# Attention's scores and row maxima on one ring of seven PSUM banks, reductions over two banks, output transposes after the weighing

## The chip, the cores and the metric

The kernel runs on one core of a Trainium2 chip. The metric is the device time of one launch in microseconds (us), as the median of the runs. The profile is one execution on that core.

## What is computed

A two-layer block on 2048 tokens of width 256: a residual layer that adds a depooled context scan, a residual layer with a gated LoRA product, cross attention of 16 heads over 3649 keys (1601 of the context and 2048 of the tokens), and a mixture of experts in which each token goes through two of eight low-rank feed-forward networks. The change touches the attention alone:

```
qkv = (x @ w_qkv.T).reshape(B, N, 3, H, D).transpose(2, 0, 3, 1, 4)
k = jnp.concatenate([extra_k, k], axis=2)
v = jnp.concatenate([extra_v, v], axis=2)
attn = jnp.einsum('bhnd,bhmd->bhnm', q * scale, k).astype(jnp.float32)
attn = jax.nn.softmax(attn, axis=-1).astype(dtype)
out = jnp.einsum('bhnm,bhmd->bhnd', attn, v)
out = out.transpose(0, 2, 1, 3).reshape(B, N, C)
return out @ w_proj.T + b_proj
```

with 16 heads of dimension 16, and scale 1/4.

## The kernel before, in words

Attention runs in 16 blocks. A block is one group of 4 heads by 512 queries, and has 29 steps; a step is one tile of 128 keys (the last has 65). Two things are computed of every block, one block apart.

- **Maxima**, one block ahead. For each of 4 tiles of 128 queries, 4 heads and 8 chunks of up to 512 keys, TensorE multiplies queries by keys into one PSUM bank of 128x512 (`maxima` of the tensor queue, line 1373; the 65 keys left over of four tiles share a bank, line 1370), and VectorE reduces the bank to one column (`maxima` of the vector queue, line 1074; the left-over ones line 1072). That is 116 banks a block, 4 a step. At step 22 (`NEGATE`) VectorE takes the maximum over the chunks and negates it (lines 1083, 1088, 1092), at step 24 (`TURN`) TensorE turns the result (`turn_maxima`, line 1382), ScalarE copies it (`keep_turned`, line 676) and a DMA puts it as two more rows under the queries, so that the score comes out with its maximum subtracted.
- **Scores**: 4 matmuls a step (`scores`, line 1398), one for each head, into a bank each; ScalarE's exponential of a bank (line 704) writes PX; `weigh` (line 1411) multiplies PX by V into `pv_ps`, one step behind, 4 heads side by side. After the last step ScalarE copies `pv_ps` (`evacuate`, line 683), TensorE transposes it at step 2 of the next block (`turn_out`, line 1420), ScalarE copies that (`take_out`, line 690) and VectorE divides by the sums at step 5 (`normalise_out`, lines 1105 and 1106).

Each engine runs its queue in the order in which it is written; semaphores hold the engines together: `mx_mm` and `mx_red` count matmuls and reductions of the maxima, `qk_mm` and `exp_done` those of the scores, `pv_mm` the weighings. One bank of the eight is `pv_ps`. Four (`mx_ps`) are a ring for the maxima and, once a block each, for the turned maxima and the transposed output: a matmul waits until the slot 4 places before it in the ring is read. Three (`sc_ps`) are a ring for the scores: a score waits for the exponential of the score three before it. From step 4 of the last block on (`S_WIDER`), where no maxima are left, scores use all seven. TensorE's order within a step is written out at the end of its queue: 5 maxima go with an even step and 3 with an odd one, an odd step's last score is behind the weighing, and the weighing of step kt-1 ends step kt. Before block 0 there are 36 steps (7 of "block" -2, 29 of "block" -1) with maxima alone.

Heads 0 and 2 (and the maxima with even n) lie in rows 0 to 63 of TensorE's array, heads 1 and 3 in rows 64 to 127.

Of the kernel before, what the change touches and what calls it, by code (L numbers as in the profile page):

```python
# [44 lines left out]
E, RK, FF = 8, 64, 1024  # L45
NF = FF // P
# [26 lines left out]
def build(nc, a, out):  # L73
# [14 lines left out]
    with ctx:  # L88
# [196 lines left out]
        def first_m(kt):  # L285

            return 4 * kt + kt % 2 * (kt < KT)

        def m_op(i, kt, k):

            n = 4 * LEAD + first_m(kt) + k
            return i + 1 + n // OPS, n % OPS

        def m_count(kt):
            return first_m(kt + 1) - first_m(kt)
# [4 lines left out]
        ring = []  # L300
        for i in range(-2, BLOCKS):
            for kt in range(NEGATE if i == -2 else 0, KT):
                for k in range(m_count(kt)):
                    ahead, n = m_op(i, kt, k)
                    if 0 <= ahead < BLOCKS:
                        ring.append(("m", ahead, n))
                    if k == 0 and kt == 2 and i >= 1:
                        ring.append(("out", i - 1, 0))
                if kt == TURN and 0 <= i + 1 < BLOCKS:
                    ring.append(("turn", i + 1, 0))  # L310
        ring.append(("out", BLOCKS - 1, 0))
        place = {slot: n for n, slot in enumerate(ring)}
        M_BANKS = [mx_ps[0][:, 0, :], mx_ps[0][:, 1, :], mx_ps[1][:, 0, :], mx_ps[1][:, 1, :]]

        def ring_bank(slot):
            return M_BANKS[place[slot] % 4]
# [14 lines left out]
        S_OPS = BLOCKS * KT * G  # L331
        S_WIDER = ((BLOCKS - 1) * KT + 4) * G
        S_BANKS = [*M_BANKS, *(b[:, :] for b in sc_ps)]

        def score_slot(n):
            return (n - S_WIDER) % len(S_BANKS) if n >= S_WIDER else 4 + n % SB

        score_bank, score_after, held = {}, {}, {}
        for n in range(S_OPS):
            slot = score_slot(n)  # L340
            score_bank[n] = S_BANKS[slot]
# [1272 lines left out]
```

## Time and profile before

| what | value |
|---|---|
| median of 3 runs | 1652.58 us (1650.52, 1652.58, 1659.85) |
| profiled execution, its own time | 1655.11 us |
| its span | 1653.2 us |
| TensorE busy | 1553.8 us, 94% |
| VectorE busy | 1362.8 us, 82% |
| ScalarE busy | 1117.5 us, 68% |
| reductions of 128x512 (line 1074) | 1792, 1105.7 us, 681 ns each |
| exponentials (line 704) | 1798, 931.8 us, 604 ns each |
| chain that ended last, by engine | PE 75%, DVE 14%, ACT 7% |

PE is TensorE's matmul and PEld its weight load, DVE is VectorE, ACT is ScalarE, and mx_ps, sc_ps and pv_ps are the banks. Maxima alone run from 177.6 us of the span on, the first score is at 263.4, the last reduction of a block's maxima at 1376.3 and the last weighing at 1457.6. A block lasts 75.3 us. The duration of an instruction's record is longer than the distance between two that follow each other without a wait.

### The profile page before, as it was taken

How to read it: one execution, taken by the hardware profiler on the slowest of the kernel's cores; microseconds unless marked ns; L12 is line 12 of the kernel's file. 1: busy time of each engine (PE TensorE's matmuls, PEld its weight loads, DVE VectorE, ACT ScalarE, POOL GpSimd, SP SyncE). 2: the span in 40 equal slices, each digit the busy share in tenths (PEclk: the TensorE clock that was granted, in tenths of full speed). 3: DMA queues.
4: the chain of work that ended last, by engine and by line, in shares of the span. 5: the costliest groups of instructions: out<-in, count | busy, mean ns of one | idle time of the engine just before them, and what ended most of it. 6: DMA issues, size and time to landing. Idle time of an engine off the chain costs nothing.

```text
span 1653.2 us, 27352 instructions
## 1 busy us (share of the span) xinstructions
PE 1553.8 (94%) x10267; PEld 779.9 (47%) x10267; DVE 1362.8 (82%) x2669; ACT 1117.5 (68%) x2203; POOL 148.1 (9%) x182
## 2 busy tenths in 40 slices
PE   4799999999999999999999999999999999878993
PEld 3679544444444444444444444444444443247882
DVE  6776898999999999999999999999999993133554
ACT  3344004878888888888888888888888888954431
POOL 0500440000000000000000000000000000005652
PEclk9879656999999999999999999999999999999997
DMA  6423403000000110000003000000610000002225
GB/s 191 145 64 122 141 1 82 1 11 1 11 11 1 40 40 11 1 11 1 11 2 79 11 1 11 1 11 1 135 30 11 1 1 2 1 26 90 84 75 181
DMA packets 51753, 68.17 MB, mean 41 GB/s; under 512 B 21207, under 2 KB 32478, under 8 KB 51614
## 3 DMA queue, kind: packets, MB, share of 16 engines
q1 hardware_dynamic: 44444, 53.06, 11.1%
q0 software_dynamic: 5536, 12.35, 2.4%
q8 instruction: 82, 1.34, 0.4%
q10 hardware_dynamic: 1642, 1.01, 0.3%
q14 instruction: 49, 0.40, 0.1%
HBM read 43.26 MB, written 22.87 MB: 40 GB/s over the span
## 4 chain that ended last, share of the span: by engine, by line
PE 75%; DVE 14%; ACT 7%; issue 2%; DMA 1%; POOL 0%; SPq 0%; ACTq 0%; DVEq 0%; POOLq 0%
PE pv_ps L1411 25%; PE sc_ps L1398 18%; PE mx_ps L1373 16%; DVE mp L1074 8%; PE mx_ps L1222 7%; ACT PX L704 6%; PE sc_ps L1222 4%; PE pv_ps L1222 1%; PE mx_ps L1370 1%; PE mx_ps L1382 1%; PE sc_ps L1497 1%; PE mx_ps L1420 1%; PE sc_ps L1248 0%; PE mx_ps L1398 0%; DVE X L1209 0%
## 5 line engine op out<-in xcount | busy, mean ns | idle before, releaser
L1074 DVE TENSOR_REDUCE mp<-mx_ps 128x1 f32<-128x512 f32 x1792 | 1105.7, 681 | 51.9 <-PE mx_ps L1373 46.5
L704 ACT ACTIVATE PX<-sc_ps 128x512 f32<-128x512 f32 x1798 | 931.8, 604 | 217.8 <-PE sc_ps L1398 217.0
L1398 PE MATMUL sc_ps<-QS,KB 50*128 50x512 f32 x1798 | 590.0, 435 | 3.6 <-ACT PX L704 1.2
L1373 PE MATMUL mx_ps<-KB,QS 48*128 48x512 f32 x1792 | 572.7, 476 | 11.6 <-ACT raw L690 7.6
L1411 PE MATMUL pv_ps<-PX,Vg 128*32 128x512 f32 (+1 forms) x3712 | 499.0, 607 | 6.6 <-ACT PX L704 6.5
L1398 PEld LDWEIGHTS sc_ps<-QS,KB 50*128 50x128 f32 x1798 | 274.3, 184 | 289.9 <-ACT PX L704 273.2
L1373 PEld LDWEIGHTS mx_ps<-KB,QS 48*128 48x128 f32 x1792 | 278.5, 193 | 264.0 <-DVE mp L1074 197.5
L1411 PEld LDWEIGHTS pv_ps<-PX,Vg 128*32 128x32 f32 (+1 forms) x3712 | 75.7, 108 | 144.5 <-issue 98.6
L532 POOL COPY Vg<-V 128x256 f32<-128x256 f32 (+1 forms) x32 | 11.7, 377 | 934.9 <-PE pv_ps L1411 934.9
L741 ACT ACTIVATE GE<-mx_ps 128x1024 f32<-128x1024 f32 x39 | 37.9, 1024 | 46.1 <-PE mx_ps L1222 46.1
L552 POOL DMA_INDIRECT XG<-xn_d,slot_tok x39 | 38.0, 974 | 333.8 <-DMA xn_d<-xn 322.2
L676 ACT ACTIVATE mrow<-mx_ps 8x512 f32<-8x512 f32 x16 | 9.4, 586 | 80.1 <-PE mx_ps L1382 78.8
L1370 PEld LDWEIGHTS mx_ps<-KB,QS 48*128 48x128 f32 x256 | 35.5, 199 | 32.9 <-DVE mp L1074 30.0
L558 POOL DMA_INDIRECT y_d<-YS,slot_row x39 | 42.4, 1087 | 43.4 <-DVE YS L1187 37.3
L1105 DVE RECIPROCAL rcp<-raw 128x16 f32<-128x16 f32 x16 | 3.9, 243 | 51.1 <-ACT raw L690 51.1
L1370 PE MATMUL mx_ps<-KB,QS 48*128 48x66 f32 x256 | 39.8, 283 | 1.4 <-DVE mp L1074 0.6
L1222 PE MATMUL mx_ps<-UT,W 64*128 64x128 f32 x624 | 40.2, 278 | 0.0
L1222 PEld LDWEIGHTS mx_ps<-UT,W 64*128 64x128 f32 x624 | 36.4, 188 | 6.2 <-DVE UT L1170 5.3
L1222 PE MATMUL sc_ps<-GE,W 128*64 128x128 f32 x624 | 38.5, 276 | 0.0
L1170 DVE COPY UT<-sc_ps 128x256 f32<-128x256 f32 (+1 forms) x20 | 8.4, 418 | 34.2 <-PE sc_ps L1222 34.2
L734 ACT ACTIVATE XT<-sc_ps 128x512 f32<-128x512 f32 (+1 forms) x20 | 11.7, 587 | 34.7 <-PE sc_ps L1497 34.7
L1222 PEld LDWEIGHTS sc_ps<-GE,W 128*64 128x64 f32 x624 | 33.6, 137 | 2.6 <-issue 0.3
(215 smaller groups left out, 995.4 us busy)
## 6 DMA issues: line engine op xcount, KB each, us to landing
KB<-k_parts SPq DMA_DIRECT2D x56, 128.0 KB, 2.9
k_parts<-PB SPq DMA_DIRECT2D x8, 512.0 KB, 4.3
q_parts<-PB SPq DMA_DIRECT2D x8, 512.0 KB, 5.2
QS<-q_parts SPq DMA_DIRECT2D x32, 128.0 KB, 2.5
KB<-k_parts SPq DMA_DIRECT2D x56, 64.0 KB, 3.2
k_parts<-CP SPq DMA_DIRECT2D x2, 1664.0 KB, 8.5
X<-in_x SPq DMA_DIRECT2D x1, 2048.0 KB, 14.6
QS<-q_parts SPq DMA_DIRECT2D x32, 64.0 KB, 2.3
```

Source lines behind the costliest of these rows:

```text
L552: pool.indirect_dma_start(out=XG[j % XR][:, :], out_offset=None, in_=xn_d[:, :], in_offset=bass.IndirectOffsetOnAxis(ap=slot_tok[:, j:j + ...
L558: pool.indirect_dma_start(out=y_d[:, :], out_offset=bass.IndirectOffsetOnAxis(ap=slot_row[:, j:j + 1], axis=0), in_=YS[j % YR // 2][:, j % ...
L704: act.activation(PX[(KT * i + kt) % PR][0:r, h, :], score_bank[n][0:r, :], ACT.Exp, scale=D ** -0.5).then_inc(exp_done, 1)
L741: act.activation(GE[j % 4][:, :, :], mx_ps[j % 2][:, :, :], ACT.Gelu).then_inc(gelu_done, 1)
L1074: v.reduce_max(mp[:, 4 * t + q, c:c + 1], bank, AX).then_inc(mx_red, 1)
L1222: return pe.matmul(o, l, r, start=start, stop=stop)
L1370: ins = pe.matmul(bank[:, 66 * tt:66 * tt + 66], QS[qb][row, j, tt * P:(tt + 1) * P].bitcast(F32R), KB[g % 2][row, j, c * CH:KCOLS].bitcas ...
L1373: ins = pe.matmul(bank, QS[qb][row, j, t * P:(t + 1) * P].bitcast(F32R), KB[g % 2][row, j, c * CH:c * CH + CH].bitcast(F32R), start=True, ...
L1382: ins = pe.matmul(ring_bank(slot)[0:2 * MR * PAIRS, t * P:(t + 1) * P], mst[:, t, :, :, :].rearrange("p s r j -> p (s r j)"), ident, start ...
L1398: pe.matmul(score_bank[n][0:r, :], KB[g % 2][row, j, kt * P:kt * P + r].bitcast(F32R), QS[qb][row, j, :].bitcast(F32R), start=True, stop=T ...
L1411: ins = pe.matmul(pv_ps[32 * h:32 * h + 32, :], Vg[0:r, kt, h, :], PX[(KT * i + kt) % PR][0:r, h, :], start=kt == 0, stop=kt == KT - 1)
L1420: ins = pe.transpose(ring_bank(slot)[:, t * P:(t + 1) * P], oT[:, t * P:(t + 1) * P], ident)
```

## The change

The seven banks besides `pv_ps` become one tensor, `ring_ps`, and one ring. A plan made while the program is built gives each use (a maximum's matmul, a score, the turned maxima, the transposed output) the bank that was given out longest ago, and two maxima that are reduced together the two neighbouring banks of which the later given is oldest. A use waits for what read its bank last.

VectorE reduces two banks in one instruction (`paired_maxima`) for 6 of every 8 maxima. Each step has 4 maxima now. Steps alternate over the whole run of blocks (29 is odd, so the parity of a step in its block flips from block to block): in an even one TensorE issues maxima 0 and 1, scores 0 and 1, maxima 2 and 3, score 2; in an odd one maximum 0, score 3 of the step before, scores 0 and 1, maxima 2 and 3, maximum 1, scores 2 and 3. Then comes the weighing of the step before, and only then, at steps 2 and 24, the output's transposes or the turned maxima. The turned maxima are four transposes in place of four matmuls by the identity. The scores' wider ring of the last block goes away, being the rule throughout.

```diff
+RB = 7
-        sc_ps = [ctx.enter_context(nc.psum_tensor(f"sc_ps{i}", [P, 512], F32)) for i in range(SB)]
         pv_ps = ctx.enter_context(nc.psum_tensor("pv_ps", [P, 512], F32))
-        mx_ps = [ctx.enter_context(nc.psum_tensor(f"mx_ps{i}", [P, 2, 512], F32)) for i in range(2)]
+        ring_ps = ctx.enter_context(nc.psum_tensor("ring_ps", [P, RB, 512], F32))
+        mx_ps = [ring_ps[:, 0:2, :], ring_ps[:, 2:4, :]]
+        sc_ps = [ring_ps[:, 4 + i, :] for i in range(3)]
...
+        def take(slot, bank):
+
+            user_before[slot] = used_by.get(bank)
+            used_by[bank] = slot
+            bank_of[slot] = bank
+            oldest.remove(bank)
+            oldest.append(bank)
...
+            if len(ks) == 2:
+                low = min(range(RB - 1), key=lambda b: max(oldest.index(b), oldest.index(b + 1)))
+                banks = [low, low + 1]
...
         def wait_ring(pe, slot):
 
-            at = place[slot] - 4
-            if at < 0:
+            if user_before[slot] is None:
                 return
-            kind, i, n = ring[at]
+            kind, i, n = user_before[slot]
             if kind == "m":
-                pe.wait_ge(mx_red, i * OPS + n + 1)
+                pe.wait_ge(mx_red, red_at[i, n])
+            elif kind == "s":
+                pe.wait_ge(exp_done, i + 1)
...
+            def paired_maxima(i, n):
+
+                c, t, j = SPANS[n // 2]
+                v.wait_ge(mx_mm, mm_at[i, n + 1])
+                both = both_banks(i, n)
...
+                else:
+                    v.reduce_max(mp[:, 4 * t:4 * t + 4, c].rearrange("p (s j) -> p j s", s=2)[:, j], both, AX).then_inc(mx_red, 1)
...
-                    ins = pe.matmul(ring_bank(slot)[0:2 * MR * PAIRS, t * P:(t + 1) * P], mst[:, t, :, :, :].rearrange("p s r j -> p (s r j)"), ident,
-                                    start=True, stop=True)
+                    ins = pe.transpose(ring_bank(slot)[0:2 * MR * PAIRS, t * P:(t + 1) * P], mst[:, t, :, :, :].rearrange("p s r j -> p (s r j)"), ident)
...
                 for kt in range(NEGATE if i == -2 else 0, KT):
-                    maxima_of(kt, 0, 1)
+                    if i < 0:
+                        maxima_of(kt, 0, 1, 2, 3)
+                    elif (i * KT + kt) % 2 == 0:
+                        maxima_of(kt, 0, 1)
+                        scores_of(kt, 0, 1)
+                        maxima_of(kt, 2, 3)
+                        scores_of(kt, 2)
+                    else:
+                        maxima_of(kt, 0)
+                        scores_of(kt - 1, 3)
+                        scores_of(kt, 0, 1)
+                        maxima_of(kt, 2, 3, 1)
+                        scores_of(kt, 2, 3)
+                    weigh_last(kt)
                     if kt == 2 and i >= 1:
                         turn_out(i - 1)
-                    if kt % 2 == 0:
-                        scores_of(kt, 0)
-                        maxima_of(kt, 1, m_count(kt) - 1)
-                        scores_of(kt, 1, 2)
-                        maxima_of(kt, m_count(kt) - 1, m_count(kt))
-                        scores_of(kt, 3)
-                    else:
-                        maxima_of(kt, 1, 3)
-                        scores_of(kt, 0, 1, 2)
                     if kt == TURN and 0 <= i + 1 < BLOCKS:
                         turn_maxima(i + 1)
-                    weigh_last(kt)
-                    if kt % 2:
-                        scores_of(kt, 3)
```

TensorE's queue in the middle of a block, before: an even step from the score that the odd step left to its weighing, then an odd step (1373 maxima, 1398 scores, 1411 weighing; a bracket names the semaphores that a row waits for).

```order
L1398 MATMUL sc_ps<-QS,KB 128x512 [waits exp_done]
L1373 MATMUL mx_ps<-KB,QS 128x512 [waits mx_red]
L1398 MATMUL sc_ps<-QS,KB 128x512 [waits exp_done]
L1373 MATMUL mx_ps<-KB,QS 128x512 [waits mx_red] x3
L1398 MATMUL sc_ps<-QS,KB 128x512 [waits exp_done] x2
L1373 MATMUL mx_ps<-KB,QS 128x512 [waits mx_red]
L1398 MATMUL sc_ps<-QS,KB 128x512 [waits exp_done]
L1411 MATMUL pv_ps<-PX,Vg 32x512 [waits exp_done]
L1411 MATMUL pv_ps<-PX,Vg 32x512 x3
L1373 MATMUL mx_ps<-KB,QS 128x512 [waits mx_red] x3
L1398 MATMUL sc_ps<-QS,KB 128x512 [waits exp_done] x3
L1411 MATMUL pv_ps<-PX,Vg 32x512 [waits exp_done]
```

The same queue now, an odd step and then the even one down to its maxima 2 and 3 (1426 maxima, 1446 scores, 1459 weighing).

```order
L1426 MATMUL ring_ps<-KB,QS 128x512 [waits mx_red]
L1446 MATMUL ring_ps<-QS,KB 128x512 [waits mx_red]
L1446 MATMUL ring_ps<-QS,KB 128x512 [waits exp_done] x2
L1426 MATMUL ring_ps<-KB,QS 128x512 [waits mx_red] x2
L1426 MATMUL ring_ps<-KB,QS 128x512 [waits exp_done]
L1446 MATMUL ring_ps<-QS,KB 128x512 [waits mx_red]
L1446 MATMUL ring_ps<-QS,KB 128x512 [waits exp_done]
L1459 MATMUL pv_ps<-PX,Vg 32x512 [waits exp_done]
L1459 MATMUL pv_ps<-PX,Vg 32x512 x3
L1426 MATMUL ring_ps<-KB,QS 128x512 [waits exp_done] x2
L1446 MATMUL ring_ps<-QS,KB 128x512 [waits mx_red] x2
L1426 MATMUL ring_ps<-KB,QS 128x512 [waits exp_done] x2
```

The sixth row is the odd step's score 2: it waits for a reduction now (by the plan's ring that of the odd step's own maximum 0, the first row), where every score waited for exponentials before. The even step ends with its score 2, which waits for a reduction of the step before, and the weighing. No score stands right behind a weighing any more without a maximum beside it.

VectorE's queue from step 22 on of one block, before (1083, 1088 and 1092 are the negated maxima).

```order
L1074 TENSOR_REDUCE mp<-mx_ps 128x1 [waits mx_mm] x50
L1083 TENSOR_REDUCE mm<-mp 128x16 [waits mx_red]
L1074 TENSOR_REDUCE mp<-mx_ps 128x1 [waits mx_mm,dve]
L1088 TENSOR_SCALAR mst<-mm 128x8x2 [waits mrow_mm]
L1074 TENSOR_REDUCE mp<-mx_ps 128x1 [waits mx_mm]
L1092 SCALAR_TENSOR_TENSOR mst<-mm,mst 128x8x2 [waits dve]
L1074 TENSOR_REDUCE mp<-mx_ps 128x1 [waits mx_mm] x30
```

And now, of a block whose step 22 is an odd one (1103 one bank, 1114 two).

```order
L1114 TENSOR_REDUCE mp<-ring_ps 128x2 [waits mx_mm] x2
L1123 TENSOR_REDUCE mm<-mp 128x16 [waits mx_red]
L1103 TENSOR_REDUCE mp<-ring_ps 128x1 [waits mx_mm,dve]
L1128 TENSOR_SCALAR mst<-mm 128x8x2 [waits mrow_mm]
L1114 TENSOR_REDUCE mp<-ring_ps 128x2 [waits mx_mm]
L1132 SCALAR_TENSOR_TENSOR mst<-mm,mst 128x8x2 [waits dve]
L1103 TENSOR_REDUCE mp<-ring_ps 128x1 [waits mx_mm]
L1114 TENSOR_REDUCE mp<-ring_ps 128x2 [waits mx_mm] x2
```

Two steps are now five reductions, three of two banks and two of one.

## Rows read from the trace of the kernel before

**Rows 1.** Windows (busy time of each engine): maxima alone, and scores alone

```profile
177.60:266.20 88.60, 87.70 (x176) 44.26 (x175) 87.51 (x151) 1.64 (x3) 34.94 (x41) 0.50 0.13 39
...
1376.30:1457.60 81.30, 73.08 (x457) 22.44 (x453) 8.48 (x24) 75.65 (x150) 0.00 (x0) 1.00 0.00 1
```

**Rows 2.** Waits from 400 to 1200 us: in total, times, longest

```profile
PEld sc_ps L1398 <- ACT PX L704: 176.5, 349, 0.8
...
PEld mx_ps L1373 <- DVE mp L1074: 126.0, 202, 0.8
DVE mp L1074 <- PE mx_ps L1373: 31.7, 66, 0.8
```

**Rows 3.** Timeline, two steps in mid-block: start, length, instruction [idle before]

```profile
821.88 1.06 PE L1411 MATMUL pv_ps<-PX,Vg 128*32 128x512 f32 x8
822.87 0.74 PE L1373 MATMUL mx_ps<-KB,QS 48*128 48x512 f32 x3
823.22 0.63 PE L1398 MATMUL sc_ps<-QS,KB 50*128 50x512 f32 x3
823.74 4.12 ACT L704 ACTIVATE PX<-sc_ps 128x512 f32<-128x512 f32 x8 [0.87 <-PE sc_ps L1398]
823.78 1.06 PE L1411 MATMUL pv_ps<-PX,Vg 128*32 128x512 f32 x8
824.77 0.49 PE L1398 MATMUL sc_ps<-QS,KB 50*128 50x512 f32 x1
...
826.44 0.49 PE L1398 MATMUL sc_ps<-QS,KB 50*128 50x512 f32 x1
826.86 1.07 PE L1411 MATMUL pv_ps<-PX,Vg 128*32 128x512 f32 x8
```

**Rows 4.** Groups by form, 400 to 1200 us, line 1074 and 1072

```profile
L1074 DVE TENSOR_REDUCE mp<-mx_ps 128x1 f32<-128x512 f32 x1189 | 735.0, 681 | 35.5 <-PE mx_ps L1373 31.7
...
L1072 DVE TENSOR_REDUCE mp<-mx_ps 128x4 f32<-128x260 f32 x44 | 18.6, 423 | 6.3 <-PE mx_ps L1370 6.3
```

**Rows 5.** Page, costliest groups: ScalarE over two banks, in the mixture of experts

```profile
L741 ACT ACTIVATE GE<-mx_ps 128x1024 f32<-128x1024 f32 x39 | 37.9, 1024 | 46.1 <-PE mx_ps L1222 46.1
```

**Rows 6.** Timeline: a first matmul after a weighing, and its reduction

```profile
802.53 0.72 PE L1373 MATMUL mx_ps<-KB,QS 48*128 48x512 f32 x3
...
803.06 5.00 DVE L1074 TENSOR_REDUCE mp<-mx_ps 128x1 f32<-128x512 f32 x8 [0.52 <-PE mx_ps L1373]
```

**Rows 7.** Timeline: VectorE without waits, and a weight load that it releases

```profile
807.98 0.24 DVE L1105 RECIPROCAL rcp<-raw 128x16 f32<-128x16 f32 x1
...
808.60 3.67 DVE L1074 TENSOR_REDUCE mp<-mx_ps 128x1 f32<-128x512 f32 x6
...
810.53 0.18 PEld L1373 LDWEIGHTS mx_ps<-KB,QS 48*128 48x128 f32 x1 [0.35 <-DVE mp L1074]
```

**Rows 8.** Timeline, VectorE at step 22: the maximum over the chunks

```profile
699.66 0.29 DVE L1083 TENSOR_REDUCE mm<-mp 128x16 f32<-128x128 f32 x1
699.98 0.69 DVE L1074 TENSOR_REDUCE mp<-mx_ps 128x1 f32<-128x512 f32 x1
```

**Rows 9.** Timeline: turned maxima and their copy; output's transposes, the wait after, the next block's

```profile
480.42 0.93 PE L1382 MATMUL mx_ps<-cst,mst 128*8 128x128 f32 x7
...
481.49 0.59 ACT L676 ACTIVATE mrow<-mx_ps 8x512 f32<-8x512 f32 x1
...
798.89 0.66 PE L1420 MATMUL mx_ps<-cst,oT 128*128 128x128 f32 x4
...
801.11 0.47 PE L1373 MATMUL mx_ps<-KB,QS 48*128 48x512 f32 x1 [0.61 <-ACT raw L690]
...
874.18 0.66 PE L1420 MATMUL mx_ps<-cst,oT 128*128 128x128 f32 x4
```

**Rows 10.** Timeline, last block: weighings two steps apart

```profile
1426.25 1.06 PE L1411 MATMUL pv_ps<-PX,Vg 128*32 128x512 f32 x8 [0.22 <-ACT PX L704]
...
1430.39 1.07 PE L1411 MATMUL pv_ps<-PX,Vg 128*32 128x512 f32 x8 [0.22 <-ACT PX L704]
```

More of the change, by code:

```diff
@@ new lines, in take, with plan_maxima @@
+        def take(slot, bank):
[4 more added lines that the diff above has]
+            oldest.append(bank)
+        def plan_maxima(i, kt, *ks):
+            ahead = m_op(i, kt, ks[0])[0]
+            if not 0 <= ahead < BLOCKS:
+                return
+            at = len(set(red_at.values())) + 1
+            banks = [oldest[0]]
+            if len(ks) == 2:
+                low = min(range(RB - 1), key=lambda b: max(oldest.index(b), oldest.index(b + 1)))
+                banks = [low, low + 1]
+            for k, bank in zip(ks, banks):
+                n = m_op(i, kt, k)[1]
+                take(("m", ahead, n), bank)
+                mm_at[ahead, n] = len(mm_at) + 1
+                red_at[ahead, n] = at
@@ L301, in build, with plan_scores @@
+        def plan_scores(i, kt, *heads):
+            for h in heads:
+                if i >= 0:
+                    take(("s", (i * KT + kt) * G + h, 0), oldest[0])
         for i in range(-2, BLOCKS):
             for kt in range(NEGATE if i == -2 else 0, KT):
[L303 to L308, printed above, removed]
+                if i < 0:
+                    plan_maxima(i, kt, 0, 1)
+                    plan_maxima(i, kt, 2, 3)
+                elif (i * KT + kt) % 2 == 0:
+                    plan_maxima(i, kt, 0, 1)
+                    plan_scores(i, kt, 0, 1)
+                    plan_maxima(i, kt, 2, 3)
+                    plan_scores(i, kt, 2)
+                else:
+                    plan_maxima(i, kt, 0)
+                    plan_scores(i, kt - 1, 3)
+                    plan_scores(i, kt, 0, 1)
+                    plan_maxima(i, kt, 2, 3)
+                    plan_maxima(i, kt, 1)
+                    plan_scores(i, kt, 2, 3)
+                if kt == 2 and i >= 1:
+                    take(("out", i - 1, 0), oldest[0])
@@ L309, in build @@
                 if kt == TURN and 0 <= i + 1 < BLOCKS:
[L310 to L313, printed above, removed]
+                    take(("turn", i + 1, 0), oldest[0])
+        take(("out", BLOCKS - 1, 0), oldest[0])
         def ring_bank(slot):
-            return M_BANKS[place[slot] % 4]
+            return ring_ps[:, bank_of[slot], :]
@@ L329, in wait_ring, with score_bank @@
                 pe.wait_ge(mrow_ready, i + 1)
[L331 to L341, printed above, removed]
-            score_after[n] = held.get(slot)
-            held[slot] = n
+        def score_bank(n):
+            return ring_bank(("s", n, 0))
         def pair(i):
@@ L1081, in first @@
                 def first():
-                    v.wait_ge(mx_red, (i + 1) * OPS)
+                    v.wait_ge(mx_red, max(red_at[i, n] for n in range(OPS)))
                     link(v.reduce_max(mm[:, :, :, :].rearrange("p t s j -> p (t s j)"), mp[:, :, :], AX))
@@ L1429, in _, with maxima_of @@
                     pe.wait_ge(ones_in, 32 * min(i // NQ + 1, 2))
-                def maxima_of(kt, first, last):
-                    for k in range(first, last):
+                def maxima_of(kt, *ks):
+                    for k in ks:
                         ahead, n = m_op(i, kt, k)
@@ L1439, in scores_of @@
                         if i >= 0:
-                            scores(i, kt, h)
+                            scores(*divmod(i * KT + kt, KT), h)
                 def weigh_last(kt):
```

63 lines of the change are left out of this document (39 added, 24 removed).

## The prediction

> **What bounds the kernel now.** I read the busy shares first, and they mislead: TensorE and VectorE are both nearly full all through attention, so either could be the bound. The waits of the middle blocks say more [rows 2]: the largest is TensorE's for ScalarE before a score (176.5 us of 800), the next TensorE's for VectorE before a maximum (126.0), while VectorE waits for TensorE 31.7 us only. Then the timeline of two steps [rows 3]. They repeat every 826.86 - 821.88 = 4.98 us, and the period is one closed chain: weighing to first matmul 0.99 (821.88 to 822.87); three pairs of matmuls to the next weighing 0.91; that weighing 0.99; then from 824.77, where the odd step's last score is issued, to 826.44, where the even step's last score may start; and 0.42 from a lone matmul to the weighing. The 1.67 us in between are the ring of three score banks: issue to exponential 0.53 (823.22 to 823.74), that exponential's slot 0.49, the next one's 0.59, and 0.05 until TensorE sees it. Sum 0.99 + 0.91 + 0.99 + 1.67 + 0.42 = 4.98. So the three-bank score ring sets the pace.
>
> VectorE is close behind. Six reductions without a wait take 3.67 us [rows 7], five distances and a record of 0.68: 0.598 each. Eight are 4.78 of the 4.98.
>
> **The pair's price.** A record is 681 ns for 512 elements and 423 for 260 [rows 4], so 1.02 ns an element, or 1.04 if a few of the 423 are waiting; with 1.04 the record of two banks is 1.21 and its distance 1.13. Three pairs and two singles are 3 x 1.13 + 2 x 0.598 = 4.59 us, 0.065 less for each pair. No row shows VectorE over two banks. Bounds: twice a single, 1.196, if it starts anew at the second bank, and below, 1.06, if the distance held nothing but 1024 elements at 1.04. ScalarE's row over two banks, 1024 ns against 604 for one, shows no new start there [rows 5], so I take 1.13.
>
> The Trainium skill (Perfetto Trace Analysis, Optimizing Scalar/DVE Operations) gives about 125 ns of overhead for a VectorE instruction on PSUM. By that a pair would save 125 ns, not the 65 of the rows, and its distance would be 1.07.
>
> **The new loop.** I walk two steps with the rows' distances, time 0 at the even step's first matmul: a matmul first after a weighing is ready for its reader 0.53 later (802.53 to 803.06, [rows 6]), one behind others 0.43; a first pair in different rows of the array takes 0.34, later pairs 0.235; a read that ends frees TensorE 0.05 later (a reduction ends at 808.60 + 2 x 0.598 + 0.68 = 810.48, the load comes at 810.53 [rows 7]). Call the even step's pairs A and B, the odd step's reductions C (single), D (pair), F (single).
>
> - A: reduction from 0.53, B from 1.67, C from 2.80 to 3.48.
> - TensorE is at the weighing at 1.13 and through at 2.12; C's matmul is ready at 2.66, before VectorE wants it.
> - Scores 0 and 1 of the odd step at 2.46; D waits for B's banks until 2.94, and reduces from 3.47; F to 5.20.
> - Score 2 reuses C's bank: 3.48 + 0.05 = 3.53. The queue alone would let it go at 3.28, beside F's matmul. Score 3 goes with it, the weighing is at 3.53 + 0.42 = 3.95 and the next even step at **4.95**.
>
> The exponentials are off this path: the weighing needs none younger than a whole weighing. So the score ring's chain is gone, and what is late next is a chain through VectorE: A, B, C, score 2, weighing, A. VectorE idles 0.28 before A. Per block 14.5 x 4.95 = 71.8 us.
>
> In the walk a pair holds both banks to its end, which costs D's matmul 0.24 us (2.94 for 2.70); only 0.07 of it reaches VectorE, in a place with 0.28 to spare, and score 2 waits for C whatever D does. A rule of the Trainium skill speaks against pairs (same page and section): where an engine isn't saturated but causes bubbles elsewhere, breaking up instructions lets work complete sooner. It is rival 5.
>
> **Once a block.** A block lasts 75.3 us now (798.89 to 874.18, [rows 9]), against 14.5 x 4.98 = 72.3. Of the new one:
> - Output's transposes: 4 at 0.11, some 0.49 with the first [rows 9], behind the weighing. They go straight into the loop before A: 0.39 (the matmul behind them is ready in 0.43, not 0.53). Before C there is a slack of 0.14: 0.24. The 0.61 us wait for the copy [rows 9] goes, since the bank is asked for seven uses on. Mean 0.31.
> - Turned maxima: as transposes 4 in place of 8 matmul records at 0.11 [rows 9], the same 0.39 before A. Before C, ScalarE's copy of 0.59 also holds the next exponentials, and the score that needs one: 0.40. With their bank's next user 0.46 and 0.40; mean 0.43.
> - Normalising takes VectorE 0.62 (807.98 to 808.60, [rows 7]): all of it between B and C, 0.34 before A, where 0.28 is idle. Mean 0.48.
> - The maximum over the chunks: 0.32 from its start to the next reduction's (699.66 to 699.98, [rows 8]), and some 0.12 before it, in which it waits for the reduction ahead of it to end, so 0.44; with the two short steps behind it 0.31 or 0.44. Mean 0.38.
> - Left-over keys: 4 small matmuls in place of one, 0.15 in all.
> - ScalarE's copy of `pv_ps` at a block's edge is done before the weighing that wants it: 0. Block loads are issued as far ahead as before, on SP and POOL: 0.
>
> Sum 1.75; a block 71.8 + 1.75 = 73.6, a gain of 1.7. From 263.4 to 1376.3 us are 14.8 blocks: **25 us**. Bounds of the once-a-block sum: 1.0, if the idle before A takes more of it, and 3.0.
>
> **Before and after the blocks.** With maxima alone VectorE is busy 87.5 of 88.6 us [rows 1], so 72 pairs give 72 x 0.065 = **4.7 us** (0 to 9). With scores alone, 81.3 us for 36 steps, ScalarE is busy 75.7 [rows 1]. Eleven of the steps still had three banks, and the last block's pairs of steps take 1430.39 - 1426.25 = 4.14 [rows 10]. With seven banks from the start, and the odd step's last score ahead of the weighing, ScalarE's eight exponentials and one wait of 0.2 make 4.07; 18 x 4.07 + 3.5 for copies and turns is 76.8: **4.5 us** (2 to 6). The rest of the kernel has the same instructions: 0.
>
> **Sum.** 25 + 4.7 + 4.5 = 34 us off the profiled execution's 1655.1: **1621 us**. That execution is 2.5 us above the median of the three runs, 1652.6, which I leave as scatter. Against the median it is 1.9% faster. About 0.5%, 8 us, is what a measurement tells from no change.
>
> **Rivals.**
> 1. *The read of two banks costs as much as two reads* (1.196). Each period has two pairs in the loop, so 0.13 x 14.5 x 14.8 = 28 us and 4.7 come back: 1654. For it: no row of VectorE across banks. Against: rows 4 and 5. Chance 0.12.
> 2. *Slower: the read costs more than two reads.* Beyond 1.196 the loop through A and B pays double: at 1.28 the period is 5.25, 0.27 us above today's, and the time 1621 + 0.15 x 2 x 214 + 11 = 1696; at 1.22, 1666. It decides from 1.20 on. Nothing in the rows speaks for it but that the output is two columns. Chance 0.05.
> 3. *The turns still stall the ring*: ScalarE copies between exponentials, and the score and the pair that want its banks come at once. Once a block 3.0 for 1.75: 1640. For it: today's 0.61 us wait; against: seven banks. Chance 0.14.
> 4. *Less overhead than I take*: the lower bound of 1.06 for a pair. The period is 4.81 and the time 1621 - 0.14 x 214 - 5 = 1586. Against: 0.598 for 512 elements. Chance 0.10. The 125 ns of the Trainium skill (above) come close to this.
> 5. *Slower: the banks that pairs hold longer stop TensorE on its path.* If D's 0.24 lay on the loop, every period would pay it: 1621 + 0.24 x 214 = 1672. It decides where D's release comes after C's, which in the walk is 0.59 later (2.94 against 3.53). Chance 0.04. The rule on breaking up instructions (above) would have it so.
>
> **Chances and range.** My forecast has 0.55, with a range of its own of 1608 to 1636. Faster by over 0.5% (below 1644): forecast, 3 and 4, 0.79. Within 0.5%: rival 1, 0.12. Slower: rivals 2 and 5, 0.09. The range of 8 in 10 leaves out rivals 4, 2 and 5, holds rival 1, and below the forecast's own it reaches for a pair of 1.09: 1598 to 1654.
>
> **What would show it.** Period of two steps 4.95 in mid-block, with VectorE idle 0.28 once in it, waiting for TensorE; score 2 of the odd step released by a single reduction; the wait of scores for ScalarE nearly gone; records of the pairs 1.21 us; a block of 73.6; scores alone 77 us. Wrong if the pair's record is 1.28 or more, or if the period is bound by exponentials again.

## The result and the profile after

The changed kernel takes **1640.39 us** (median of 6 runs, 1639.17 to 1643.07) and the kernel before 1656.21 (6 runs beside them, 1650.05 to 1664.05): a ratio of 0.991, interval 0.988 to 0.993. It is faster, and by 0.9%, where the forecast had 1.9% and 1621 us. The profiled execution took 1639.17 us. Its page, of the kernel after (busy time of the engines, the chain that ended last, the costliest groups):

```profile
PE 1491.5 (91%) x10203; PEld 705.2 (43%) x10203; DVE 1325.5 (81%) x1955; ACT 1118.7 (68%) x2203; POOL 147.8 (9%) x182
...
PE 55%; DVE 38%; ACT 4%; issue 2%; DMA 1%; POOL 0%; SPq 0%; DVEq 0%; POOLq 0%; ACTq 0%
...
L735 ACT ACTIVATE PX<-ring_ps 128x512 f32<-128x512 f32 (+1 forms) x1856 | 960.3, 604 | 197.3 <-PE ring_ps L1446 193.1
L1114 DVE TENSOR_REDUCE mp<-ring_ps 128x2 f32<-128x1024 f32 x698 | 830.5, 1220 | 68.3 <-PE ring_ps L1426 58.0
```

VectorE has moved into the chain that ended last (38%, for 14% before), chiefly with the pairs of line 1114, as a loop through VectorE would have it. The waits of 400 to 1200 us, after, which answer to [rows 2]:

```profile
PEld ring_ps L1426 <- DVE mp L1114: 127.0, 189, 0.9
...
PEld ring_ps L1426 <- ACT PX L735: 74.0, 93, 0.8
...
PEld ring_ps L1446 <- DVE mp L1103: 46.6, 138, 0.9
```

The largest wait of before, a score's for ScalarE (176.5 us), is not among the leading ones now. In its place scores wait for a single reduction (line 1103), 138 times. Here are two steps in mid-block, after (timeline: start, length, instruction, idle before), which answer to [rows 3]:

```profile
820.41 0.50 PE L1426 MATMUL ring_ps<-KB,QS 48*128 48x512 f32 x2
...
820.98 2.36 DVE L1114 TENSOR_REDUCE mp<-ring_ps 128x2 f32<-128x1024 f32 x2
...
821.53 1.06 PE L1459 MATMUL pv_ps<-PX,Vg 128*32 128x512 f32 x8
...
823.25 0.68 DVE L1103 TENSOR_REDUCE mp<-ring_ps 128x1 f32<-128x512 f32 x1
...
823.99 0.50 PE L1446 MATMUL ring_ps<-QS,KB 50*128 50x512 f32 x2
824.02 1.23 DVE L1114 TENSOR_REDUCE mp<-ring_ps 128x2 f32<-128x1024 f32 x1
824.42 0.16 PEld L1459 LDWEIGHTS pv_ps<-PX,Vg 128*32 128x32 f32 x8 [0.25 <-ACT PX L735]
...
825.42 0.50 PE L1426 MATMUL ring_ps<-KB,QS 48*128 48x512 f32 x2
```

Read as the prediction's loop, from A's first matmul: A's reduction starts at 0.57 (820.98). A and B follow each other, and C starts at 2.84 and ends at 3.52 (823.25 + 0.68 = 823.93). Score 2 goes 0.06 later, with score 3 in the same row (x2), and the weighing at 4.01 (824.42). The next even step comes at 5.01 (825.42), and over other undisturbed pairs of steps of this trace the period is 5.00. The order of events is the one of the walk; the period of before was 4.98.

By stages of the two profiled executions (us of the span; the windows after, with the engines' busy time, PEclk being the granted clock of TensorE, are below):

| stage | before | after | change | forecast |
|---|---|---|---|---|
| to the first reduction | 177.6 | 177.4 | -0.2 | 0 |
| first reduction to first score (maxima alone) | 85.75 | 79.55 | -6.2 | -4.7 |
| first score to last reduction (blocks) | 1112.95 | 1104.2 | -8.7 | -25 |
| last reduction to last weighing (scores alone) | 81.3 | 77.0 | -4.3 | -4.5 |
| the rest | 195.6 | 199.1 | +3.5 | 0 |

```profile
177.40:256.90 79.50, 56.62 (x160) 23.63 (x157) 79.42 (x74) 0.59 (x1) 34.93 (x41) 0.50 0.14 42
256.90:1361.20 1104.30, 1069.00 (x7132) 407.10 (x7129) 1021.13 (x1142) 906.44 (x1754) 9.10 (x24) 1.00 0.08 20
1361.20:1438.20 77.00, 67.93 (x448) 20.26 (x448) 8.51 (x24) 74.26 (x149) 0.00 (x0) 1.00 0.01 1
1438.20:1637.40 199.20, 160.00 (x1712) 137.53 (x1704) 98.04 (x232) 67.14 (x99) 80.38 (x78) 0.90 0.28 95
```

The miss is in the second window: 16 of the 25 us did not come. There the granted clock is full (1.00) and VectorE is busy for 92% of the time. The 0.5 in the first window is the lower of TensorE's two levels (1.2 GHz), as in [rows 1]. The difference of the two spans, 15.9 us, is the sum of the changes in the table.

### The profile page after: what moved, and what is told of

Same layout as the page of the kernel before. It is cut to its first block, busy times and chain, and to the rows that moved or that the text cites. A ratio compares the mean times of both kernels' runs of the same rounds, so it can differ in the third digit from the quotient of the medians.

```text
span 1637.4 us, 26504 instructions
## 1 busy us (share of the span) xinstructions
PE 1491.5 (91%) x10203; PEld 705.2 (43%) x10203; DVE 1325.5 (81%) x1955; ACT 1118.7 (68%) x2203; POOL 147.8 (9%) x182
## 4 chain that ended last, share of the span: by engine, by line
PE 55%; DVE 38%; ACT 4%; issue 2%; DMA 1%; POOL 0%; SPq 0%; DVEq 0%; POOLq 0%; ACTq 0%
DVE mp L1114 30%; PE pv_ps L1459 16%; PE ring_ps L1426 14%; PE ring_ps L1275 12%; PE ring_ps L1446 7%; DVE mp L1103 2%; ACT PX L735 2%; PE pv_ps L1275 1%; PE ring_ps L1423 1%; PE ring_ps L1546 1%; PE ring_ps L1468 1%; PE ring_ps L1435 0%; PE ring_ps L1301 0%; DMA attn<-y_d 0%; DVE attn L1146 0%
## 5 line engine op out<-in xcount | busy, mean ns | idle before, releaser
L735 ACT ACTIVATE PX<-ring_ps 128x512 f32<-128x512 f32 (+1 forms) x1856 | 960.3, 604 | 197.3 <-PE ring_ps L1446 193.1
L1114 DVE TENSOR_REDUCE mp<-ring_ps 128x2 f32<-128x1024 f32 x698 | 830.5, 1220 | 68.3 <-PE ring_ps L1426 58.0
L1426 PE MATMUL ring_ps<-KB,QS 48*128 48x512 f32 x1792 | 497.9, 480 | 51.9 <-DVE mp L1114 33.2
L1446 PE MATMUL ring_ps<-QS,KB 50*128 50x512 f32 (+1 forms) x1856 | 478.5, 434 | 7.0 <-DVE mp L1103 5.6
L1426 PEld LDWEIGHTS ring_ps<-KB,QS 48*128 48x128 f32 x1792 | 206.0, 192 | 498.1 <-DVE mp L1114 211.9
L1103 DVE TENSOR_REDUCE mp<-ring_ps 128x1 f32<-128x512 f32 x396 | 269.7, 681 | 9.9 <-PE ring_ps L1426 9.7
L1446 PEld LDWEIGHTS ring_ps<-QS,KB 50*128 50x128 f32 (+1 forms) x1856 | 206.2, 184 | 104.3 <-DVE mp L1103 65.1
L770 ACT ACTIVATE GE<-ring_ps 128x1024 f32<-128x1024 f32 x39 | 37.9, 1024 | 48.2 <-PE ring_ps L1275 48.2
L704 ACT ACTIVATE mrow<-ring_ps 8x512 f32<-8x512 f32 x16 | 9.4, 588 | 77.7 <-PE ring_ps L1435 77.7
L586 POOL DMA_INDIRECT y_d<-YS,slot_row x39 | 42.4, 1088 | 45.6 <-DVE YS L1240 39.5
L1275 PE MATMUL ring_ps<-UT,W 64*128 64x128 f32 x624 | 41.2, 283 | 0.0
L1423 PEld LDWEIGHTS ring_ps<-KB,QS 48*128 48x128 f32 x256 | 28.1, 199 | 27.6 <-DVE mp L1114 14.3
L1275 PE MATMUL ring_ps<-GE,W 128*64 128x128 f32 x624 | 38.5, 276 | 0.0
```

Source lines behind the costliest of these rows:

```text
L586: pool.indirect_dma_start(out=y_d[:, :], out_offset=bass.IndirectOffsetOnAxis(ap=slot_row[:, j:j + 1], axis=0), in_=YS[j % YR // 2][:, j % ...
L735: act.activation(PX[(KT * i + kt) % PR][0:r, h, :], score_bank(n)[0:r, :], ACT.Exp, scale=D ** -0.5).then_inc(exp_done, 1)
L770: act.activation(GE[j % 4][:, :, :], mx_ps[j % 2][:, :, :], ACT.Gelu).then_inc(gelu_done, 1)
L1103: v.reduce_max(mp[:, 4 * t + q, c:c + 1], bank, AX).then_inc(mx_red, 1)
L1114: v.reduce_max(mp[:, 4 * t:4 * t + 4, c].rearrange("p (s j) -> p j s", s=2)[:, j], both, AX).then_inc(mx_red, 1)
L1275: return pe.matmul(o, l, r, start=start, stop=stop)
```

## Experiments

Names as in the prediction: A and B are the even step's pairs, C, D (pair) and F the odd step's reductions. The kernel before measured 1654.99, 1654.72, 1655.31 and 1655.14 us beside these runs, for 1656.21 beside the change's own runs. The change itself was not run again, so the experiments are held against its 1640 us, and a difference of 3 us, which is what medians of the kernel before differ by (1652.58 to 1656.21), means nothing. Intervals are of the ratio to the kernel before.

### Which chain bounds which kernel

**Half of the exponentials, before.** ScalarE takes 256 of 512 columns from the fourth step on; the rest of the weights is left out.

```diff
-act.activation(PX[(KT * i + kt) % PR][0:r, h, :], score_bank[n][0:r, :], ACT.Exp,
+w = QB if KT * i + kt < PR else QB // 2
+act.activation(PX[(KT * i + kt) % PR][0:r, h, 0:w], score_bank[n][0:r, 0:w], ACT.Exp,
```

> The kernel before, but ScalarE's exponentials take only the first 256 of the 512 columns of a score bank (the rest of the weights keeps the values of the first three steps): half of the exponentials is left out. If the kernel before is bound by the ring of three score banks, as the prediction says, the two exponentials in its chain (0.49 and 0.59 us) shrink by some 0.21 each, the period of two steps falls from 4.98 to where VectorE's eight reductions bind, 4.8 or a little over, and the time falls by some 30 us, to about 1620 to 1625; the wait of scores for ScalarE nearly goes. Rival: VectorE or TensorE set the pace before, and the exponentials only seemed to: no change, within 5 us of 1655.

Measured: 1612.48 (1609.79 to 1612.67), ratio 0.974 (0.971 to 0.976), 43 us less. The two steps take 4.78 (weighings 2.76 and 2.02 apart), which is eight reductions at 0.598, and TensorE's wait for VectorE is now its largest (waits of this kernel, 400 to 1200 us; the first row is ScalarE, idle now):

```profile
ACT PX L705 <- PE sc_ps L1399: 354.6, 436, 1.6
PEld mx_ps L1374 <- DVE mp L1075: 170.9, 404, 0.8
PEld sc_ps L1399 <- ACT PX L705: 137.3, 186, 0.8
```

So the exponentials did set the pace of the kernel before, and VectorE stood 0.20 us behind, as the prediction read it. Of the 43 us 35.5 lie in the blocks (1077.4 us from the first score to the last reduction for 1112.9, or 0.17 a period) and 9.6 in the stage with scores alone, 71.7 us for 81.3; the other stages took 2.3 us more. The expectation had the scores' wait for ScalarE nearly gone; it fell only from 176.5 to 137.3 us, though it no longer sets the pace.

**Half of the exponentials, after.** The same edit on the change.

> The change, with the same half of the exponentials left out. If no exponential lies in the new loop (A, B, C, score 2, weighing), the period of two steps stays 5.00; only the stage with scores alone, in which ScalarE is the bound, gets shorter (77 us to some 73), and a few tenths of a us a block where ScalarE's copies push the exponentials: 1630 to 1638. Rival: exponentials still set the pace of the change, which then gains as much as the kernel before: 1610 or less.

Measured: 1627.65 (1625.77 to 1628.91), ratio 0.983 (0.981 to 0.986). The blocks last 1104.9 us from first score to last reduction, for 1104.2, and the period is 5.00. Of the 12.7 us against the change 9.7 lie in the scores-alone stage, 67.3 us for 77.0, where I had expected 73. The rest lies in stages that the edit does not touch (194.5 us behind the last weighing for 199.1). No exponential is in the new loop.

**C halved, and F halved.** The reduction's columns go from 512 to 256; half of such chunks is left out of the maxima. VectorE is spared the same 0.27 us a period in both.

```diff
-                            maxima(ahead, n)
+                            maxima(ahead, n, CH // 2)
```
```diff
-                            maxima(ahead, n + 1)
+                            maxima(ahead, n + 1, CH // 2)
```

> The change, with reduction C (the odd step's single one ahead of the pair) over 256 of the 512 columns; a half of every such chunk is left out of the maxima. It saves VectorE 0.27 us in each period of two steps. If the loop A, B, C, score 2, weighing is what binds, all of it is gained: period 5.00 to 4.73, and 1640 - 0.27 x 214 = 1582, with some left over for what comes next in line: 1582 to 1595. Rival (TensorE binds, or the exponentials): no change, 1640.

> The change, with reduction F (the odd step's single one behind the pair, last of the two steps) over 256 of the 512 columns: VectorE saves the same 0.27 us in a period as with half of C, but F lies behind the point at which score 2 is released, so it is in no loop if A's reduction already finds VectorE idle. By the loop: no change, 1636 to 1642, and VectorE's idle time before A grows from 0.3 to 0.55. Rival, VectorE's sum of work binds: as with half of C, some 1585 to 1600.

Measured: F halved 1639.50 (1636.48 to 1640.80), ratio 0.990 (0.987 to 0.992), no change. C halved 1614.31 (1610.41 to 1617.99), ratio 0.975 (0.971 to 0.978), 26 us less. The same work taken off VectorE is worth nothing behind score 2's release and 26 us ahead of it. That shows that C's end is on the path and what VectorE does behind it is not, which is the loop A, B, C, score 2. But 26 is not 57: a second limit was near. The two steps with C halved (timeline):

```profile
820.93 0.50 PE L1426 MATMUL ring_ps<-KB,QS 48*128 48x512 f32 x2
...
821.50 2.36 DVE L1114 TENSOR_REDUCE mp<-ring_ps 128x2 f32<-128x1024 f32 x2
...
823.77 0.41 DVE L1103 TENSOR_REDUCE mp<-ring_ps 128x1 f32<-128x256 f32 x1
...
824.00 0.50 PE L1426 MATMUL ring_ps<-KB,QS 48*128 48x512 f32 x2 [0.22 <-DVE mp L1114]
...
824.53 1.23 DVE L1114 TENSOR_REDUCE mp<-ring_ps 128x2 f32<-128x1024 f32 x1 [0.35 <-PE ring_ps L1426]
...
824.89 0.16 PEld L1459 LDWEIGHTS pv_ps<-PX,Vg 128*32 128x32 f32 x8 [0.36 <-ACT PX L735]
...
825.88 0.50 PE L1426 MATMUL ring_ps<-KB,QS 48*128 48x512 f32 x2
```

D's matmuls wait for B's pair to release both of its banks (823.86, they go at 824.00). From there D, F and two scores take 0.89 to the weighing, and 0.99 more to A. That is 0.57 + 2.36 + 0.14 + 0.89 + 0.99 = 4.95. In most periods of the same run D's matmul goes 0.05 behind the release, and the period is 4.87; in others it is up to 4.97 (806.03 to 811.00). So under the loop through C (5.00) lies one through B and D, of rival 5's kind, only 0.03 to 0.13 lower. That second loop is read from this trace; no run takes it away.

**Score 3 ahead of C's matmul.** Since all banks are taken seven uses back, this hands C's bank to the step's last score, not to the last but one.

```diff
-                        maxima_of(kt, 0)
                         scores_of(kt - 1, 3)
+                        maxima_of(kt, 0)
                         scores_of(kt, 0, 1)
```

(the same in the list that gives out the banks)

> The change, with the odd step's first two uses swapped: score 3 of the step before ahead of C's matmul. All banks are still taken seven uses back, so score 2 of the odd step now gets score 3's bank (its exponential ends at about 3.2 of the period) and the step's last score gets C's (free at 3.53). The loop through C then ends 0.3 before the weighing and not 0.42: 5.00 - 0.1 = 4.90 by C's release alone. With C halved the run showed a second loop just below, through A, B, B's release, D's matmul and 0.88 to the weighing, at 4.87 or 4.95 of a period. So the period should fall from 5.00 to 4.90 to 4.95, a gain of 0.05 to 0.10 x 214 = 11 to 21 us: 1619 to 1630. Rival: the last-but-one score waits for the exponential instead, and nothing is gained, 1640; or C's matmul, now behind score 3, comes too late for VectorE (ready at 2.78, wanted at 2.93).

Measured: 1637.37 (1634.88 to 1640.67), ratio 0.989 (0.987 to 0.992): not to be told from the change, and the period is 5.00 still (timeline, that kernel):

```profile
822.76 0.68 DVE L1103 TENSOR_REDUCE mp<-ring_ps 128x1 f32<-128x512 f32 x1
...
822.99 0.50 PE L1426 MATMUL ring_ps<-KB,QS 48*128 48x512 f32 x2 [0.23 <-DVE mp L1114]
...
823.56 0.43 PE L1446 MATMUL ring_ps<-QS,KB 50*128 50x512 f32 x1
823.92 0.16 PEld L1459 LDWEIGHTS pv_ps<-PX,Vg 128*32 128x32 f32 x8 [0.25 <-ACT PX L735]
```

C ends at 823.44 (822.76 + 0.68), and the weighing comes 0.48 later, where the change has 0.49 (823.93 to 824.42). I had counted on the path from C's bank to the weighing being 0.12 shorter when the last score takes that bank. In the change the last score goes beside the last but one, in one row of the timeline, so it adds next to nothing to the path, and there was nothing to save. Here the last score goes 0.57 behind D's first matmul (822.99 to 823.56), as it does with C halved (824.00 to 824.57), so in this period it stands behind D rather than behind C.

### The pairs

**A and B as two reductions each**, banks and order as in the change.

```diff
-                            paired_maxima(ahead, n)
+                            if i < 0:
+                                paired_maxima(ahead, n)
+                            else:
+                                maxima(ahead, n)
+                                maxima(ahead, n + 1)
```

(and the same for n + 2)

> The change with the even step's two pairs A and B reduced by one instruction a bank, on the same banks; pairs D stay. Loop theory: C comes 2 x 0.065 later, less the 0.04 by which A may start earlier, and all of it is in the period: 0.09 to 0.13 x 214 = 19 to 28 us more, 1660 to 1668. Rival (banks held to a pair's end cost more than a pair saves): less than 1640 us.

**D as two reductions.**

```diff
-                            paired_maxima(ahead, n + 2)
+                            maxima(ahead, n + 2)
+                            maxima(ahead, n + 3)
```

> The change with the odd step's pair D reduced by one instruction a bank. Loop theory: D and F are followed by 0.28 us of idle VectorE, so 0.065 more there costs nothing: 1640 us within 3, the idle time before A shorter by 0.06. Rival (VectorE's busy time sets the pace): 0.065 x 214 = 14 us more, 1654.

Measured: A and B split 1660.16 (1655.97 to 1666.74), ratio 1.004 (1.001 to 1.006), with a period of 5.09. D split 1637.13 (1634.53 to 1640.23), ratio 0.989 (0.986 to 0.993), with a period of 5.00. The even step with A and B split (timeline, that kernel; line 1434 are maxima's matmuls):

```profile
820.22 0.50 PE L1434 MATMUL ring_ps<-KB,QS 48*128 48x512 f32 x2
...
820.75 3.08 DVE L1103 TENSOR_REDUCE mp<-ring_ps 128x1 f32<-128x512 f32 x5 [0.28 <-PE ring_ps L1434]
...
822.90 1.12 PE L1434 MATMUL ring_ps<-KB,QS 48*128 48x512 f32 x3
```

The first reduction starts 0.53 behind its matmul, where the pair starts at 0.57: a pair waits for the second of two matmuls. Splitting two pairs costs 2 x 0.065 and gives these 0.04 back, which is the 0.09. The pair saves what it was priced at, in the loop only, and outside it nothing. Since B's banks come free one by one, D's first matmul goes 2.68 into the period here (822.90) and not 3.07 as in the change (823.48), and the kernel is slower all the same. Without the pairs in the loop the change would be slower than the kernel before.

### The order and the banks

**One ring of seven with before's order**, single reductions.

```diff
-        place = {slot: n for n, slot in enumerate(ring)}
-        M_BANKS = [mx_ps[0][:, 0, :], mx_ps[0][:, 1, :], mx_ps[1][:, 0, :], mx_ps[1][:, 1, :]]
+        BANKS7 = [mx_ps[0][:, 0, :], mx_ps[0][:, 1, :], mx_ps[1][:, 0, :], mx_ps[1][:, 1, :], *(b[:, :] for b in sc_ps)]
```

> The kernel before with one thing changed: its maxima and scores take banks from one ring of seven, oldest first; single reductions and order of the work as before. If the three-bank score ring set the 4.98 us of two steps, VectorE's 8 x 0.598 is next: period near 4.82, 0.16 x 214 = 34 us less than before, about 1620 to 1630 us, so the ring alone is worth more than the whole change. Rival (VectorE was the bound already, or the order of the steps): within 5 us of before.

Measured: 1673.40 (1668.34 to 1677.97), ratio 1.011 (1.006 to 1.015), period 5.13. A miss. Seven pooled banks are worse than four and three here (timeline, that kernel; line 1408 are scores, 1387 maxima):

```profile
826.38 0.50 PE L1408 MATMUL mx_ps<-QS,KB 50*128 50x512 f32 x1
...
826.92 1.08 ACT L718 ACTIVATE PX<-mx_ps 128x512 f32<-128x512 f32 x2
...
827.57 0.18 PEld L1408 LDWEIGHTS mx_ps<-QS,KB 50*128 50x128 f32 x1 [0.41 <-ACT PX L718]
...
828.06 0.50 PE L1408 MATMUL mx_ps<-QS,KB 50*128 50x512 f32 x1
...
828.49 0.16 PEld L1421 LDWEIGHTS pv_ps<-PX,Vg 128*32 128x32 f32 x8 [0.25 <-ACT PX L718]
```

The step that begins at 826.38 has ten uses of seven banks before its weighing. The eighth waits for the exponential of the first, and the tenth (828.06) for one more exponential. It is the chain of before over again, and this even step lasts 3.10 us from weighing to weighing (825.39 to 828.49), for 3.08 before. What is longer is the odd step, 2.03 for 1.90: by the bank list its last score now takes the bank of the even step's last maximum and waits for VectorE. No run isolates that part.

**The odd step's scores 2 and 3 behind the weighing.**

```diff
+                        if i or kt:
+                            scores_of(kt - 1, 2, 3)
                         maxima_of(kt, 0, 1)
...
-                        scores_of(kt, 2, 3)
```

> The change with scores 2 and 3 of an odd step issued behind the weighing. Loop theory (A, B, C, score 2, weighing, A holds the period at 5.00 us): that chain is cut, since the weighing no longer stands behind a score that waits for reduction C. Next late is weighing, scores 2 and 3, their exponentials, weighing: 0.53 + 0.48 + 0.60 + 0.05 = 1.67, 0.99, then the odd step's 1.2 and 0.99, so a period near 4.85 and a time near 1640 - 0.15 x 214 = 1608 us. Rival (VectorE or TensorE's own work sets the pace, not the wait of score 2): period 5.00 as before, 1640 us.

Measured: 1730.06 (1725.26 to 1742.25), ratio 1.047 (1.042 to 1.053), a miss; the period is 5.31 (3.10 and 2.21). The loop through C is gone, but the even step now has nine uses. In the timeline its scores go at 826.59, their exponentials start at 827.12, and the last score waits for one until 828.26. Some 16 of the 90 us are not the period's: the stage with scores alone takes 93.1 us for 77.0.

**Three maxima in the even step and five in the odd one**, each step's scores in it, banks given out by a search over the whole order.

```diff
                         maxima_of(kt, 0, 1)
+                        scores_of(kt, 0, 1, 2, 3)
+                        maxima_of(kt, 2)
+                    else:
+                        maxima_of(kt - 1, 3)
                         scores_of(kt, 0, 1)
-                        maxima_of(kt, 2, 3)
+                        maxima_of(kt, 0, 1)
                         scores_of(kt, 2)
...
+                        maxima_of(kt, 3, 2)
+                        scores_of(kt, 3)
```

> The change with 3 maxima in an even step and 5 in an odd one (pair A and single F | single C, pairs D and G), each step's four scores in the step itself, and banks given out by a search over the whole run that keeps every reuse as far back as it can. The loop theory, in its corrected form: nine uses of seven banks stand between two weighings of the odd step, so the last two wait for readers of their own stretch, the eighth for reduction C. With only a pair and a single ahead of C on VectorE, C starts when its matmul is ready, 2.66 after A's, its bank is free at 3.39 instead of 3.58, weighing at 3.81, period 4.80 for 5.00: 0.2 x 214 = 43 us off, near 1597 us. VectorE does exactly the same reductions as in the change, so the rival (VectorE's busy time or the pairs' size sets the pace) gives 1640.

Measured: 1697.34 (1688.90 to 1704.58), ratio 1.026 (1.023 to 1.030), a miss. Steps alternate irregularly around 2.93 and 2.27. My walk had left ScalarE's queue out, which I take for the cause without a run that isolates it: eight exponentials stand in a row (4.04 us), and maxima wait for them (waits of that kernel, 400 to 1200 us; line 1441 are maxima's matmuls):

```profile
ACT PX L755 <- PE ring_ps L1461: 163.0, 186, 1.5
...
PEld ring_ps L1441 <- DVE mp L1134: 93.4, 109, 1.6
PEld ring_ps L1441 <- ACT PX L755: 83.0, 137, 0.8
DVE mp L1123 <- PE ring_ps L1441: 72.2, 149, 1.7
```

### Once a block

The blocks of the change are of two kinds, by the parity of their steps: in one whose step 2 is even, step 3 lasts 3.75 us where 2.88 is usual. Timeline of that step, after (line 1468 are output's transposes, 1459 the weighing):

```profile
564.82 0.66 PE L1468 MATMUL ring_ps<-cst,oT 128*128 128x128 f32 x4
...
565.94 0.69 DVE L1103 TENSOR_REDUCE mp<-ring_ps 128x1 f32<-128x512 f32 x1 [0.46 <-PE ring_ps L1426]
...
566.68 0.49 PE L1426 MATMUL ring_ps<-KB,QS 48*128 48x512 f32 x1 [0.23 <-DVE mp L1103]
...
567.21 1.23 DVE L1114 TENSOR_REDUCE mp<-ring_ps 128x2 f32<-128x1024 f32 x1 [0.58 <-PE ring_ps L1426]
```

The transposes take one use of the ring. A pair needs two neighbouring banks, so the bank list shifts, and D's second bank becomes the one that C holds in the same step, five uses back. D's matmul waits for C's reduction, and VectorE idles 0.58 us.

**Banks by search, in the change's order**, so that no use goes to a bank five uses back.

```diff
-                low = min(range(RB - 1), key=lambda b: max(oldest.index(b), oldest.index(b + 1)))
-                banks = [low, low + 1]
...
+                            price += max(0, RB - (at + j - state[bank])) ** 2
```

(the two lines that gave out the banks of a pair, and the cost that the search keeps least over all slots)

> The change with its order of work untouched, and banks given out by a search over the whole run instead of oldest first: reuses five back (52 of them) go, all are six or more back. Theory: in every second block pair D of step 3 got a bank that the same step's reduction C had to read (0.58 us of idle VectorE there), so 0.6 us x 7 blocks = 4 us go, 1636 us; the period of 5.00 stays. Rival (bank conflicts cost all through the block, and the choice of banks sets the period): over 10 us less.

Measured: 1643.07 (1640.47 to 1649.10), ratio 0.993 (0.991 to 0.996). Step 3 fell from 3.75 to 3.28, so the banks were 0.47 of its 0.87 us. The time is no better than the change's, where 1636 was expected: a few other steps last 0.21 to 0.25 longer, which I put down to the new uses at six back, and the block is 74.85 for 74.72.

**Output's transposes and the turned maxima ahead of the weighing.**

```diff
-                    weigh_last(kt)
                     if kt == 2 and i >= 1:
                         turn_out(i - 1)
                     if kt == TURN and 0 <= i + 1 < BLOCKS:
                         turn_maxima(i + 1)
+                    weigh_last(kt)
```

> The change with the output's transposes and the turned maxima issued ahead of the weighing again, and nothing else. Theory: ahead of the weighing the turn's bank is one whose reduction (A's or the like) ends 0.7 us after TensorE gets there, and the transposes' own 0.4 us lie in the loop either way: 0.3 to 0.7 us x 31 turns = 10 to 20 us more, 1650 to 1660. Rival (their place does not matter): 1640 within 4.

Measured: 1648.54 (1643.90 to 1655.31), ratio 0.996 (0.994 to 0.999), 8 us more than the change; the period is 5.00 as in the change. Putting them behind the weighing is worth about half of the change's gain.

## Why the prediction was off

The direction was right, and so were what bounds the kernel before, the price of a pair and the order of events in the new loop; the size of the gain was not, 16 us for 34. Taken by its own steps:

- **What bounded before**: right. Half of the exponentials gives 43 us before, and none in the blocks after.
- **The pair's price**: right. Records of 1.23 and a distance of 1.13, where 2.36 is the busy time of two. With A and B split the period rises by 0.09, which is two times 0.065 less the 0.04 by which the first reduction starts earlier. So the saving is the 0.065 us of the rows and not the 0.125 that stands beside rival 4. Rivals 1, 2 and 4 fall.
- **The new loop**: right in its order, wrong by 0.05. A's reduction starts 0.57 behind its matmul, where I took 0.53 from [rows 6]. That row is of a reduction of one bank, which waits for one matmul, and a pair waits for two; the split run shows 0.53 again. The path from C's end to the weighing is 0.49 for 0.47. Period 5.00 for 4.95. Over 214 periods that is 10.7 of the 25 us. The change removed a loop of 4.98 and put one of 5.00 in its place, so that the middle of a block gained nothing. The block's gain of 0.6 us (74.72 for 75.3 [rows 9]) comes from what happens once in it. **This is the step that failed**: a difference of two sums of five rows each, 0.03 us a period wide, was given 6 us of the forecast, and 0.04 of error in one row outweighs it.
- **Once a block**: 74.72 - 14.5 x 5.00 = 2.2 for 1.75, 6.7 us over 14.8 blocks. The term that failed is output's transposes ahead of C: 0.24 was the price for the time that they take, and the step grew by 0.87. The 0.63 more, in every second block, are 4.7 of the 6.7 us; the other 2 I did not trace. Most of it (0.47) is that their use of the ring shifted which banks the pairs find. I had counted on the bank being "asked for seven uses on" and not run the bank list past the extra use. Today's 0.61 us wait is gone as foreseen: TensorE's waits for that copy are 1.3 us from 400 to 1200 us, for 13.9 before.
- **Rival 3** had 1640, which is the time measured, and this is luck: it put 3.0 on what happens once a block, for stalls of the ring, and left the period at 4.95. The stall is there, but the sum is 2.2, and the larger part of the miss is the period. That the time lies in the stated range is no credit to the sum either.
- **The room to rival 5**: wrong. The decisive distance was put at 0.59, between D's release and C's. But what follows the two is not of one length: behind D's come D, F and both scores, 0.89 to the weighing, and behind C's 0.43. D's matmul also goes at 3.07 of the period and not at 2.94. The walk's own score 2, at 3.28 by the queue and 3.53 by C, left 0.25 of room. With C halved the loop through B's release is at 4.87 to 4.97, so the room was 0.03 to 0.13. The Trainium skill's rule on breaking up instructions (Perfetto Trace Analysis, Optimizing Scalar/DVE Operations) describes this loop. It does not bind in the change: A and B split, which lets D's first matmul go 0.39 earlier, cost 20 us, and D split changed nothing.
- **Maxima alone and scores alone**: -6.2 and -4.3 for -4.7 and -4.5. Of the 1.5 us of the first beyond the pairs' price 1.0 is VectorE's waiting for TensorE, 1.6 us in that window before and 0.6 now. It is 0.6 in the one ring with single reductions too, so the ring ended it and not the pairs. In that run the scores alone take 77.7 us: the ring is most of this gain as well, as it was meant to be.
- **The rest of the kernel**: +3.5 for 0. It has the same 1712 matmul records, its TensorE is busy 160.0 us for 157.2 and the granted clock is 0.90 for 0.92. Before's stood at 195.6, and the same stage takes 195.4 to 199.9 in the profiles of the first seven experiments, none of which touches it. The times follow the granted clock: 195.4 at 0.92, 198.3 at 0.90 and 199.9 at 0.89. It is scatter of the clock, as far as these profiles show, and no effect of the change.

The terms as they came: 10.7 (period) and 6.7 (once a block) make 17.4, of which the table shows 16.3 (1104.2 - 1112.95 + 25). Less these 16.3 and the 3.5 of the rest, and with 1.3 more than forecast from the two other stages and 0.2 from the start, the forecast's 34.2 becomes 15.9. That is the difference of the two spans; the 1.1 us by which my two terms are too large I put down to rounding and to the first and last blocks.

## What to carry to other kernels

When a change takes a ring's wait away, name the loop that is late next and its period, and ask whether the difference of the two periods is larger than the error of the rows in it. Then halve one instruction inside the suspected loop and one outside it: that pair of runs told more than all reorderings. Compare what follows two releases, and not the releases alone. What set the ring's wait here is how many uses lie between two weighings, against the number of banks. Any extra use, once in a block, has to be followed through the bank list until the list is regular again.

## What the runs showed of the hardware

- A reduction over two banks of 512 columns has a distance of 1.13 us, twice 0.598 less 0.065. Twice a single, 1.196, would be a new start at the bank's edge; it was not seen.
- A matmul that is first after a weighing is ready for its reader at 0.57 us when a pair's second matmul goes with it, and 0.53 when its reader waits for it alone ([rows 6], and the first reduction with A and B split).
- Of two identical savings on VectorE at 92% busy, one gave 26 us and one nothing.
- The two loops of the change lie within 0.13 us of each other, so a cut in the first alone gives no more than that a period; half of C, 0.27 us shorter, gave 0.03 to 0.13. A and B lie in both.

Left open: why D's matmul goes 0.14 behind B's release in some periods and 0.05 in others; and whether a version that frees both loops at once, by other banks for D as well as for score 2, would come nearer to VectorE's own 4.59 us a period. It was not tried.
